# Softmax sums placed by DMA into a transposed result, and row maxima taken over two PSUM banks at a time

**Profiler page.** The page is one execution under the profiler, slowest core; times in us unless marked ns, Lnnn a source line. Parts: engine busy times, 40 slices in busy tenths (PEclk is TensorE's granted clock), DMA queues, the critical chain, the costliest instruction groups (busy, mean ns, idle before and its releaser), DMA issues. The chain is left out here.

```text
span 1896.0 us, 41435 instructions
## 1 busy us (share of the span) xinstructions
PE 1657.5 (87%) x15983; PEld 685.3 (36%) x15983; DVE 1582.8 (83%) x2833; ACT 1427.4 (75%) x2861; POOL 313.4 (17%) x620
## 2 busy tenths in 40 slices
PE   6774879565599999999999999999999999999997
PEld 5444753254494222222222222222222222222224
DVE  4752436759846999999999999999999999999982
ACT  3012546425352999999999999999999999999997
POOL 3471007526300000000000000000000000002221
PEclk9887998758797999999999999999999999999999
DMA  7114111313030000101101011010110101101001
GB/s 249 49 53 127 35 55 52 90 36 89 8 72 19 1 14 6 19 1 19 16 4 19 2 18 17 4 19 4 17 18 2 19 5 15 19 2 29 14 14 55
DMA packets 64355, 61.80 MB, mean 33 GB/s; under 512 B 10816, under 2 KB 52800, under 8 KB 64160
## 3 DMA queue, kind: packets, MB, share of 16 engines
q1 hardware_dynamic: 58016, 46.56, 10.9%
q0 software_dynamic: 6144, 12.60, 2.2%
HBM read 23.21 MB, written 22.94 MB: 24 GB/s over the span
## 5 line engine op out<-in xcount | busy, mean ns | idle before, releaser
L1646 DVE TENSOR_REDUCE at_tops<-bank 128x1 f32<-128x512 f32 x2048 | 1235.9, 680 | 23.1 <-PE bank L1497 21.9
L1598 ACT ACTIVATE experts_then_probs<-bank 128x512 f32<-128x512 f32 x2048 | 1093.1, 601 | 66.0 <-PE bank L1517 52.3
L1517 PE MATMUL bank<-queries,keys 64*128 64x512 bf16 x2048 | 631.2, 383 | 47.9 <-ACT experts_then_probs L1598 38.3
L1497 PE MATMUL bank<-keys,queries 64*128 64x512 bf16 x2048 | 644.3, 388 | 4.7 <-POOL at_shift L1410 4.3
L1533 PE MATMUL bank<-experts_then_probs,values 128*32 128x256 f32 x8192 | 641.9, 391 | 0.0
L1517 PEld LDWEIGHTS bank<-queries,keys 64*128 64x128 bf16 x2048 | 130.8, 94 | 508.1 <-ACT experts_then_probs L1598 414.0
L1533 PEld LDWEIGHTS bank<-experts_then_probs,values 128*32 128x32 f32 x8192 | 167.9, 108 | 338.9 <-ACT experts_then_probs L1598 240.3
L1429 POOL CAST at_shift<-at_neg 128x8 bf16<-128x8 f32 x64 | 14.1, 220 | 1110.1 <-DVE at_neg L1639 1110.1
L1497 PEld LDWEIGHTS bank<-keys,queries 64*128 64x128 bf16 x2048 | 137.7, 93 | 30.7 <-DVE at_tops L1646 25.1
L653 DVE COPY ep_weights<-WB 128x642 f32 x72 | 35.8, 497 | 83.2 <-DVE ep_slots L664 46.0
L1590 ACT ACTIVATE queries<-bank 3x512 bf16<-3x512 bf16 x128 | 75.3, 588 | 31.3 <-PE bank L1507 28.2
(11 more groups left out here) (253 smaller groups left out, 1493.3 us busy)
## 6 DMA issues: line engine op xcount, KB each, us to landing
queries<-operand_parts SPq DMA_DIRECT2D x192, 32.0 KB
keys<-operand_parts SPq DMA_DIRECT2D x192, 32.0 KB
sorted_pairs<-zeros SPq DMA_DIRECT2D x16, 288.0 KB, 3.3
ep_slots<-sorted_pairs SPq DMA_DIRECT2D x4, 768.0 KB, 9.3
made_of_pairs<-ep_slots SPq DMA_DIRECT2D x4, 768.0 KB, 4.2
sorted_tokens<-zeros SPq DMA_DIRECT2D x8, 312.0 KB, 3.4
x<-in_L_attn_x_dram SPq DMA_DIRECT2D x4, 512.0 KB, 6.1
experts_then_probs<-in_L_ffn_W_dram SPq DMA_DIRECT2D x1, 2048.0 KB, 9.3
```

Of the source, the lines that this page charges most:

```text
L1497: mm = nc.tensor.matmul(bank[:, unit_bank(u) + a % WIDE, :], queries[pair % 2][rows, at:at + P], keys[pair % 2][rows, kb * CHUNK:(kb + 1) ...
L1517: nc.tensor.matmul(bank[:, bank_of("score", n, s), :], keys[pair % 2][rows, at:at + P], queries[pair % 2][rows, c * CHUNK:(c + 1) * CHUNK] ...
L1598: nc.scalar.activation(probs[:, s % PR, :], bank[:, bank_of("score", n, s), :], ACT.Exp).then_inc(p_ready, 1)
L1646: nc.vector.tensor_reduce(tops[:, m % 2, h * TPC + qt, kb // WIDE:kb // WIDE + 1], bank[:, at:at + WIDE, :].rearrange("p b n -> p (b n)"), ...
```

**Old kernel.**

- time, median of 3: 1896.88 us (1896.25 to 1899.32)
- span of the profiled execution: 1896.0 us
- busy in 1000 to 1200 us (attention): TensorE: 192.35 us
- VectorE: 197.70 us
- ScalarE: 189.33 us
- GpSimd: 14.25 us
- granted TensorE clock there: 1.00
- share of the 16 DMA engines there: 0.09
- store of the output, 256 KB, issue to landing: 2.3 us

**Reference program.**

```python
    # _L1_attn_ref, q and k normalised, rotated and scaled
    scores = jnp.einsum('bqhd,bkhd->bhqk', q, k)
    attn = jax.nn.softmax(scores.astype(jnp.float32), axis=-1)
    out = jnp.einsum('bhqk,bkhd->bqhd', attn, v).reshape(b, s, HIDDEN)
    return out @ wo.T
...
    s = _L1_attn_ref(xn, ...)
    g = _silu(_L1_ffn_ref(xn, ...))
    x = x + s * g
```

**Change tried.**

- The sums of a chunk are no longer transposed by TensorE and copied again by ScalarE. They are copied once to SBUF, and SyncE issues eight small DMAs per chunk: four put the weighted values, which have features on the partitions already, into a transposed result, and four put the denominators into a small tile with 32 queries in a row. The turn of the transposed sums in the score banks is gone.
- VectorE inverts a pair's denominators from that tile; they are stored to DRAM and read back, spread over the eight feature rows of each head. GpSimd multiplies the whole transposed result of a sequence by them in four pieces of 128x512, for the first sequence at the end of the attention and for the second in the closing stage.
- The closing stage projects the transposed result without transposing it first, from eight banks. VectorE inverts the last pair's denominators there, after its work on the first of eight chunks.
- A maxima reduction covers two banks (`WIDE = 2`), 128x1024 values: 16 reductions per chunk, not 32, and the four maxima banks are two units, not four.

```diff
-def softmax_attention(k, U, V, attn, gather):
+def invert_sums(k, dve, pair):
+
+    dve.wait_ge(k.sums_in[pair % 2], 16 * 4 * (SEQ // CHUNK) * (pair // 2 + 1))
+    if pair >= 2:
+        dve.wait_ge(k.inv_stored[pair % 2], 16 * (pair // 2))
+    k.nc.vector.reciprocal(k.inverses[:, pair % 2, :], k.sums[:, pair % 2, :]).then_inc(k.inv_ready, 1)
+
+
+def store_inverses(k, sp, inverses_dram, pair):
+
+    sp.wait_ge(k.inv_ready, pair + 1)
+    sp.dma_start(inverses_dram[pair].rearrange("h (a i) -> (h a) i", i=32), k.inverses[:, pair % 2, :]).then_inc(k.inv_stored[pair % 2], 16)
+
+
+def load_inverses(k, sp, inverses_dram, scale_rows, pair):
+
+    b, p = divmod(pair, PAIRS)
+    for h in range(2):
+        to = 2 * DK * p + DK * h
+        sp.dma_start(scale_rows[to:to + DK, b * SEQ:(b + 1) * SEQ], inverses_dram[pair, h].partition_broadcast(DK)).then_inc(k.scales_in[b], 16)
+
...
-    WIDE = 1
+    WIDE = 2
...
-    SUMS_AT, SHIFTS_AT, COPY_AT = 12, 28, 4
-    NSUMS = 2 * TPC * (DK + 1)
+    SHIFTS_AT, COPY_AT = 28, 4
+    SR = 2 * QC
...
-        sumsT = sb("sumsT", [P, 2, HALF])
-        inv = sb("inv", [P, 2, QC * 2 * TPC])
-        sums_rows = sb("sums_rows", [P, 2, QC * NSUMS])
+        sumsT = sb("sumsT", [P, SR, HALF])
...
-                if s == SUMS_AT and n:
-                    turns.append(("sums", n - 1, 0))
...
+            def place_sums(n):
+                pair, c = divmod(n, QC)
+                b, p = divmod(pair, PAIRS)
+                sp.wait_ge(sums_out, n + 1)
+                if pair >= 2 and c == 0:
+                    sp.wait_ge(inv_ready, pair - 1)
+                for j in range(4):
+                    q, h = divmod(j, 2)
+                    to = 2 * DK * p + DK * h
+                    at = b * SEQ + c * CHUNK + q * HALF
+                    sp.dma_start(attnT[to:to + DK, at:at + HALF], sumsT[32 * j:32 * j + DK, n % SR, :]).then_inc(attn_in[b][n % 2], 16)
+                    rows = h * HEAD_ROWS + (2 * c + q) * 8
+                    sp.dma_start(k.sums[rows:rows + 8, pair % 2, :],
+                                 sumsT[32 * j + DK:32 * j + DK + 1, n % SR, :].rearrange("o (a i) -> o a i", a=8)).then_inc(sums_in[pair % 2], 16)
+
+            for n in range(NCHUNKS):
+                pair, c = divmod(n, QC)
+                if c == 0 and 1 <= pair < NPAIRS - 1:
+                    sp.wait_ge(p_used, n * S // G)
+                    load_rows(k, sp, U, pair + 1, 0, q_loaded[(pair + 1) % 2])
+                    load_rows(k, sp, U, pair + 1, 1, k_loaded[(pair + 1) % 2])
+                place_sums(n)
+                if c == 2 and pair:
+                    store_inverses(k, sp, inverses_dram, pair - 1)
+                if n == (NPAIRS - 1) * QC:
+                    for par in range(2):
+                        sp.wait_ge(q_loaded[par], 16 * LOADS[0] * NPAIRS // 2)
+                        sp.wait_ge(k_loaded[par], 16 * LOADS[1] * NPAIRS // 2)
+                        sp.wait_ge(k.inv_stored[par], 16 * (NPAIRS // 2 - 1))
+                    for done in range(NPAIRS - 2):
+                        load_inverses(k, sp, inverses_dram, scale_rows, done)
...
-            def normalise_sums(pair):
-                pool.wait_ge(sums_read, QC * (pair + 1))
-                pool.wait_ge(inv_ready, pair + 1)
-                of = sums_rows[:, pair % 2, :].rearrange("p (t h e) -> p t h e", h=2, e=DK + 1)
-                to = attn[:, :, pair * 2 * DK:(pair + 1) * 2 * DK]
-                nc.gpsimd.tensor_tensor(to.rearrange("p t (h e) -> p t h e", h=2), of[:, :, :, 0:DK],
-                                        bc(inv[:, pair % 2, :].rearrange("p (t h) -> p t h", h=2).unsqueeze(3), [P, NK, 2, DK]),
-                                        ALU.mult).then_inc(attn_out, 1)
...
-            normalise_sums(pair)
+            for par in range(2):
+                pool.wait_ge(attn_in[0][par], 16 * 4 * PAIRS * QC // 2)
+            pool.wait_ge(k.scales_in[0], 16 * 2 * PAIRS)
+            for c in range(QC):
+                of = slice(c * CHUNK, (c + 1) * CHUNK)
+                nc.gpsimd.tensor_tensor(attnT[:, of], attnT[:, of], scale_rows[:, of], ALU.mult).then_inc(k.attn_scaled, 1)
...
-            def transposed_sums(n):
-                pe.wait_ge(sums_out, n + 1)
-                free_bank("sums", n)
-                out = bank[:, bank_of("sums", n), 0:NSUMS].rearrange("p (q t e) -> p q t e", q=2, t=2)
-                for t in range(2):
-                    mm = nc.tensor.matmul(out[:, :, t, :], sumsT[:, n % 2, t * P:(t + 1) * P],
-                                          k.sum_columns[:, :].rearrange("p (q e) -> p q e", q=2), start=True, stop=True)
-                mm.then_inc(turned, 1)
-
...
-                    if s == SUMS_AT - 1 and n:
-                        transposed_sums(n - 1)
...
-                    act.wait_ge(turned, n - 1)
-                nc.scalar.activation(sumsT[:, n % 2, :], bank[:, O_BANK, 0:HALF], ACT.Copy).then_inc(sums_out, 1)
-
-            def read_sums(n):
-                act.wait_ge(turned, n + 1)
-                pair, c = divmod(n, QC)
-                if c == 0 and pair >= 2:
-                    act.wait_ge(attn_out, pair - 1)
-                nc.scalar.activation(sums_rows[:, pair % 2, c * NSUMS:(c + 1) * NSUMS], bank[:, bank_of("sums", n), 0:NSUMS], ACT.Copy).then_inc(sums_read, 1)
+                    act.wait_ge(attn_in[(n - 2) // (NCHUNKS // BATCH)][n % 2], attn_until(n - 2))
+                if n >= SR:
+                    act.wait_ge(inv_ready, (n - SR) // QC + 1)
+                nc.scalar.activation(sumsT[:, n % SR, :], bank[:, O_BANK, 0:HALF], ACT.Copy).then_inc(sums_out, 1)
 
...
-            def invert(pair):
-                dve.wait_ge(sums_read, QC * (pair + 1))
-                if pair >= 2:
-                    dve.wait_ge(attn_out, pair - 1)
-                of = sums_rows[:, pair % 2, :].rearrange("p (t h e) -> p t h e", h=2, e=DK + 1)
-                nc.vector.reciprocal(inv[:, pair % 2, :].rearrange("p (t h) -> p t h", h=2), of[:, :, :, DK]).then_inc(inv_ready, 1)
...
-                        invert((m - 3) // QC - 1)
+                        invert_sums(k, dve, (m - 3) // QC - 1)
...
-            for pair in range(NPAIRS - 1, NPAIRS):
-                invert(pair)
...
-    R = 4
+    R = 8
...
-            for n in range(NG + 1):
-                if n < NG:
-                    if n >= R:
-                        pe.wait_ge(taken, n - R + 1)
-                    b, c = divmod(n, GB)
-                    for t in range(TPC):
-                        mm = nc.tensor.transpose(bank[:, n % R, t * P:(t + 1) * P], attn[:, c * TPC + t, b * D:(b + 1) * D], k.ident[:, :])
-                    mm.then_inc(turned, 1)
-                if n:
-                    m = n - 1
-                    pe.wait_ge(taken, m + 1)
-                    if m >= R:
-                        pe.wait_ge(gated, m - R + 1)
-                    for t in range(TPC):
-                        mm = nc.tensor.matmul(bank[:, R + m % R, t * P:(t + 1) * P], attnT[:, m % R, t * P:(t + 1) * P], w.woT[:, :],
-                                              start=True, stop=True)
-                    mm.then_inc(projected, 1)
+            for n in range(NG):
+                pe.wait_ge(k.attn_scaled, n + 1)
+                for t in range(TPC):
+                    at = n * CHUNK + t * P
+                    mm = nc.tensor.matmul(bank[:, n % R, t * P:(t + 1) * P], attnT[:, at:at + P], w.woT[:, :], start=True, stop=True)
+                mm.then_inc(projected, 1)
+
+        @block.gpsimd
+        def _(pool):
+            for par in range(2):
+                pool.wait_ge(k.attn_in[1][par], 16 * 4 * PAIRS * GB // 2)
+            pool.wait_ge(k.scales_in[1], 16 * 2 * PAIRS)
+            for n in range(GB, NG):
+                of = slice(n * CHUNK, (n + 1) * CHUNK)
+                nc.gpsimd.tensor_tensor(attnT[:, of], attnT[:, of], scale_rows[:, of], ALU.mult).then_inc(k.attn_scaled, 1)
 
...
-                act.wait_ge(turned, n + 1)
-                if n >= R:
-                    act.wait_ge(projected, n - R + 1)
-                nc.scalar.activation(attnT[:, n % R, :], bank[:, n % R, :], ACT.Copy).then_inc(taken, 1)
...
+                if n == 1:
+                    invert_sums(k, dve, NPAIRS - 1)
...
+            store_inverses(k, sp, inverses_dram, NPAIRS - 1)
+            for par in range(2):
+                sp.wait_ge(k.inv_stored[par], 16 * NPAIRS // 2)
+            for pair in range(NPAIRS - 2, NPAIRS):
+                load_inverses(k, sp, inverses_dram, scale_rows, pair)
...
+        scale_rows = U[:, 0, 0:2, :].rearrange("p a t -> p (a t)").bitcast(F32)
+        inverses_dram = nc.dram_tensor("inverses_of_sums", (BATCH * PAIRS, 2, SEQ), F32).ap()
+        k.sums = sb(whole, "sums", [P, 2, 32])
+        k.inverses = sb(whole, "inverses", [P, 2, 32])
```

(74 more changed lines are left out.)

**Estimate beforehand.** TensorE and VectorE were taken as close to the limit together, TensorE bounding again at about 19.0 us per chunk. A gain of 36 us, less 0 to 15 us for feeding, plus 0 to 5 us of tail, gave 1858 us, 1842 to 1880.

**After the run.** Faster: a run takes 1.6% less time than it did.

The changed kernel takes 1867.84 us (median of 4, 1866.2 to 1868.9) where the kernel before takes 1898.1 us beside it (1896.25 to 1899.59): a ratio of 0.9843, 95% interval 0.9829 to 0.9857, so 30 us or 1.6% less. The profiled execution spans 1864.8 us against 1896.0.

What follows compares the result with a forecast made beforehand.

Steps and rivals of the forecast that it cites:

- TensorE sets the last step: Attention: TensorE bounds a chunk of 19.59 us; without 0.57 us of transposed sums about 19.0 us, 36 us over 64 chunks.
- the sums alone would gain 0.24 us per chunk at most: Attention: without the sums in TensorE's stream, VectorE with narrow reductions still needs 19.35 us per chunk; wide ones open the rest.
- a wide reduction costs 1.14 us: VectorE in the attention: 512 more columns cost 0.54 us, so 1.14 us per wide reduction and about 18.4 us per chunk.
- with two units VectorE can't be fed as far ahead: Attention's plain steps: VectorE needs 1.14 us against TensorE's 1.10 and catches up only at the shifts; 0 to 15 us off.
- The rival built on the same point: Attention: TensorE waits for each wide reduction, a step becomes 1.22 us, 19.9 us per chunk, or 1917 us; no chance given.
- the tail is 0 to 5 us shorter: After the attention: transposes and ScalarE's copies go, a DMA, inversion and GpSimd chain comes in; 0 to 5 us shorter.

**Why the prediction was right, and which term was wrong.**

The forecast was 1858 us, 1842 to 1880; the kernel takes 1867.84 us instead of 1898.1. The main cause is TensorE's stream: the transposed sums held it for 0.57 us once per chunk, and without them a chunk takes 19.03 us, not 19.59; over the 63 chunks from the first to the last that is 35.5 us. The tail, from ScalarE's last copy of the sums to the end of the span, gave 4.9 us of it back.

- **Forecast: TensorE sets the last step, at 19.59 us per chunk; without the sums it is about 19.0 us.** Right in mechanism and size. With two matmuls of the old shape back in TensorE's stream, read by nobody, the chunk is 19.59 us again and the time 1902.24 us. ScalarE's second copy and the turn of the transposed sums in the score banks, which stayed away in that run, are worth nothing. VectorE, the busiest engine before with 197.70 of 200 us, did not set the period.
- **Forecast: the sums alone would gain 0.24 us per chunk at most, since VectorE then needs 19.35 us; the wide reductions open the rest.** Right in mechanism. With the sums gone and narrow reductions the kernel took 1880.55 us with VectorE busy 200.00 of 200 us. The size was off: VectorE needs 19.22 us without an inversion, 19.28 in the mean, so the sums alone gained 20.4 us of the 35.5 in the attention, 0.32 us per chunk and so more than the "at most", and the wide reductions opened 15.1 us more. Wide reductions in the kernel before took 1899.67 us, no gain at all: the time that VectorE saved it spent waiting for TensorE. The two parts do not add up from their single gains: the wide reductions are worth something only once TensorE's limit has moved.
- **Forecast: a wide reduction costs 1.14 us**, worked out from one of 32 columns and one of 512. It follows the one ahead by 1.15 us. The page VectorE: DVE Perf Modes of the Trainium skill, in the section on the TRN2 errata, gives a VectorE instruction that reads PSUM a fixed 120 cycles and one per column at 0.96 GHz, which makes 658 ns for 512 columns and 1192 ns for 1024, an estimate from that page; the traces have 680 and 1216 ns, 2 to 3% more, so the page nearly agrees on the length of one instruction. By the spacing of back-to-back ones two narrow ones cost 2 x 0.598 us against 1.15 us, so a wide one saves about 0.045 us, 0.7 us per chunk.
- **Forecast: with two units VectorE can't be fed as far ahead, 0 to 15 us off.** Nothing was lost: the changed attention is shorter by the full 0.56 us per chunk. The middle of the forecast already took nothing off for it (1896.88 less 36 and about 3 us is 1858) and gave no reason for the nothing, so that this term did no harm is luck. The rival built on the same point, TensorE waiting out each wide reduction at 19.9 us per chunk and 1917 us, fell with it.
- **Forecast: the tail is 0 to 5 us shorter.** This is the step that failed: it is 4.9 us longer, 30.7 us against 25.8. The forecast named the links of the new chain (sums by DMA, inversion, store, load, products) but neither added them up nor said where the chain starts. VectorE's program put the last inversion behind its work on the first output chunk, which waits for ScalarE's table load and gate, so it began 10.9 us after the last copy. Moved ahead of that work, it began after 7.2 us, and the tail fell to 27.4 us and the time to 1862.44 us: the start is 3.3 us of the 4.9. The DMA links were undersized too: at the forecast's 2.3 us each the store and the load make 4.6 us, and from the issue of the store (1845.37 us) to the landing of the last load (1852.30 us) they took 6.9 us. The forecast of 1858 held 36 us for the attention and about 3 for the tail; the tail's sign, 8 us, is most of the miss of 10.

Open: the 1.6 us by which the tail is still longer than before with the inversion moved. Three things may make it up, and none was tried alone. The store and load are one. The start of the closing stage is another: TensorE takes it up 6.9 us after the last copy of the sums, where it was 5.5 us before, and SyncE's eight DMA issues fill 1834.50 to 1840.24 us of that stretch; that they hold the stage back is inferred from the order of times. The third is TensorE's clock in the second half of the stage, about 1.9 us by the estimate in the last section.

**What to carry to other kernels.**

When two engines are within 2% of the same period (here TensorE at 19.59 us and VectorE at 19.28), price a change by both limits: taking time from the one that sets it gains only up to the other (20.4 us of 35.5), and a faster second engine alone gains nothing, even where it is the busier one. A run that puts back only the removed engine time, with nothing waiting for it, tells which engine's time the gain was. Where work is deferred to the end, price the start of its chain by where it stands in each engine's program, not only by the length of its links.

**What the runs showed of the hardware.**

- Small DMAs can be dear to issue. SyncE's issues at the end of the changed attention (timeline; start us, us):

```profile
1834.50 0.65 SPq L1423 DMA_DIRECT2D xnT<-at_sumsT  x1
1835.20 0.64 SPq L1425 DMA_DIRECT2D sums<-at_sumsT  x1
...
1845.37 0.34 SPq L1333 DMA_DIRECT2D inverses_of_sums<-inverses  x1
```

 A transfer of 1 or 8 KB from SBUF to SBUF takes 0.62 to 0.65 us to issue, one of 16 KB to DRAM 0.34 us. Within the attention this was hidden: with eight such issues in every chunk the chunk still fell by the full 0.56 us. Ahead of the closing stage no engine works while they run. From issue to landing the DMAs here differ: 1.46 us for the 16 KB store, 4.41 us for the last of four broadcast loads of 64 KB. The page DMA: Bandwidth & Descriptors of the Trainium skill gives a fixed cost of about 2.0 us for DMAs that GpSimd issues (Anatomy of one DMA); the indirect DMAs that GpSimd issues elsewhere in this kernel landed after 2.2 to 2.5 us, near it, and the 16 KB store, which SyncE issued, landed below it.
- The granted clock in the closing stage. After the change, while TensorE projects the second sequence (window, its length, busy us of PE, PEld, DVE, ACT and POOL, then granted clock, DMA share, GB/s):

```profile
1853.70:1861.00 7.30, 6.67 (x32) 6.48 (x32) 4.97 (x7) 0.00 (x0) 3.70 (x4) 0.59 0.26 77
```

 Before the change, in the second half of the same stage:

```profile
1883.00:1892.00 9.00, 8.21 (x67) 7.33 (x65) 8.10 (x13) 7.60 (x23) 0.00 (x0) 1.00 0.60 175
```

 Of the two levels, 1.2 and 2.4 GHz, TensorE had the upper one throughout that stretch before (it had begun the stage lower, a mean of 0.57 from 1876 to 1883 us, after 4.4 us of idling), and after the change mostly the lower one, a mean of 0.59, following 6.5 us of idling for the inverses. A matmul of the projection took 394 ns in the mean over the whole stage against 307 ns before. With the last inversion first the idling is 3.1 us and the mean clock from 1848 to 1857 us is 0.62, so the clock was as low there, and the tail's gain goes with the earlier start. What the low clock costs is seen from the projection's rows, eight matmuls before at the upper level, and after the change all 32 of the second sequence behind GpSimd's products (timeline):

```profile
1887.36 1.16 PE L1691 MATMUL bank<-woT,fin_attnT 128*128 128x128 f32 x8
```

```profile
1852.46 4.93 POOL L1689 TENSOR_TENSOR xnT<-xnT,operand_parts 128x512 f32<-128x512 f32 x4 [27.06 <-DMA operand_parts<-inverses_of_sums]
1853.78 6.67 PE L1679 MATMUL bank<-woT,xnT 128*128 128x128 f32 x32 [6.53 <-POOL xnT L1689]
```

 Eight matmuls take 1.67 us (6.67 / 4) where they took 1.16 us, and a product comes every 1.23 us, so TensorE falls behind GpSimd and ends 3.06 us after the last product (1860.45 against 1857.39 us). At the upper level it would end about 1.16 us after it: an estimate from these rows of 1.9 us off the tail, which no run shows.
